# Decoder of two layers: the feed-forward's SiLU written through tanh, with the gate copied out by ScalarE and two multiplies on VectorE

## The edit

SiLU(g) = g * sigmoid(g) = 0.5 * g * (1 + tanh(g / 2)). ScalarE writes tanh of the scaled gate, then copies the unscaled gate out of the same bank, and only then releases it. VectorE makes (tanh + 1) * gate, and then multiplies this by the up bank and by one row factor 0.5 * (amax/127)^2 that holds both scales and the half.

```diff
-        finv = sb("finv", [P, 2])
+        fhalf = sb("fhalf", [P, 2])
+        fcube = sb("fcube", [P, 2])
         sg = sb("sg", [P, 2, 512])
+        gate = sb("gate", [P, 2, 512])
...
                     if v >= 2:
-                        result(act, "up", (v - 2) // 4, (v - 2) % 4)
+                        act.wait_ge(f_half, v - 1)
                     act.wait_ge(f_gate, v + 1)
-                    act.activation(sg[:, k % 2, :], pS[0], ACT.Silu,
-                                   scale=finv[:, k // 2:k // 2 + 1]).then_inc(f_silu, 1)
+                    act.activation(sg[:, k % 2, :], pS[0], ACT.Tanh, scale=fhalf[:, k // 2:k // 2 + 1])
+                    act.activation(gate[:, k % 2, :], pS[0], ACT.Copy).then_inc(f_silu, 1)
...
-                    dve.tensor_scalar(finv[:, :], amax[:, :], 1.0 / 127.0, None, ALU.mult).then_inc(f_step, 1)
+                    dve.scalar_tensor_tensor(fcube[:, :], amax[:, :], 0.5 / 127.0 ** 2, amax[:, :], ALU.mult, ALU.mult)
+                    dve.tensor_scalar(fhalf[:, :], amax[:, :], 0.5 / 127.0, None, ALU.mult).then_inc(f_step, 1)
...
+                    dve.scalar_tensor_tensor(pr[:, k % 2, :], sg[:, k % 2, :], 1.0, gate[:, k % 2, :],
+                                             ALU.add, ALU.mult).then_inc(f_half, 1)
+                    dve.wait_ge(f_half, v + 1)
                     bank, n = full(dve, "up", b, k)
-                    dve.scalar_tensor_tensor(pr[:, k % 2, :], bank[:, :], finv[:, k // 2:k // 2 + 1],
-                                             sg[:, k % 2, :], ALU.mult, ALU.mult).then_inc(gread[n], 1)
+                    dve.scalar_tensor_tensor(pr[:, k % 2, :], bank[:, :], fcube[:, k // 2:k // 2 + 1],
+                                             pr[:, k % 2, :], ALU.mult, ALU.mult).then_inc(gread[n], 1)
```

More of the change, by code:

```diff
@@ L274, in build @@
         f_silu = sem("f_gate_read")
+        f_half = sem("f_gate_times_one_plus_tanh")
         f_part = sem("f_down_part_done")
```

## The program it belongs to

```python
xq = activation_quant(rms_norm(x))        # s = 127 / max|x|; clip(round(s * x), -128, 127) / s
g = jax.nn.silu(ternary_matmul(xq, W_g))  # ternary_matmul(x, w) = x @ sign(w).T
u = ternary_matmul(xq, W_u)
p = g * u
return ternary_matmul(p, W_d)
```

## Baseline

| what | before |
| --- | --- |
| time, median of 3 (lowest to highest) | 768.91 us (765.95 to 770.3) |
| the profiled execution: its time, its span | 767.79 us, 765.9 us |
| busy over the span: TensorE, VectorE, ScalarE, GpSimd | 691.5, 436.0, 280.3, 190.9 us |
| from 120 to 240 us: TensorE, VectorE, ScalarE (sum of twelve windows) | 106.1, 76.0, 62.3 us |
| table loads of ScalarE, 1283 ns each | 18; of these 7 ahead of the feed-forward's SiLU (L1489), 4 ahead of the turned Exp (L1388), 2 ahead of the gated softmax's Exp (L1478), 1 ahead of the wide attention's first Exp (L1378, at 240.14 us) |
| SiLUs of the feed-forward (L1489) | 16, the first at 129.6 us, the last at 232.3 us |

### Its profile

The page is one execution under the profiler, slowest core; times in us unless marked ns, Lnnn a source line. Parts: engine busy times, 40 slices in busy tenths (PEclk is TensorE's granted clock), DMA queues, the critical chain, the costliest instruction groups (busy, mean ns, idle before and its releaser), DMA issues. The chain is left out here.

```text
span 765.9 us, 13139 instructions
## 1 busy us (share of the span) xinstructions
PE 691.5 (90%) x4615; PEld 541.0 (71%) x4658; DVE 436.0 (57%) x951; ACT 280.3 (37%) x639; POOL 190.9 (25%) x226
## 2 busy tenths in 40 slices
PE   8898887889999999998998998799887999999992
PEld 6555564556677889887887897545555688888882
DVE  1333576667854454653554555444662377777777
ACT  4033634964525251550470342113344422222220
POOL 4011101231212250440350332230011124334421
PEclk9999998999999999999999999997998999999997
DMA  6998610001120100110010020643330001211201
GB/s 197 211 325 207 143 23 2 1 16 40 71 75 1 28 21 26 38 36 1 22 56 0 1 43 15 155 121 66 77 68 2 1 22 41 62 41 41 58 4 55
DMA packets 36750, 46.23 MB, mean 60 GB/s; under 512 B 4192, under 2 KB 28640, under 8 KB 36704
## 3 DMA queue, kind: packets, MB, share of 16 engines
q1 hardware_dynamic: 36192, 45.49, 22.4%
q10 hardware_dynamic: 512, 0.13, 0.1%
HBM read 31.78 MB, written 13.63 MB: 59 GB/s over the span
## 5 line engine op out<-in xcount | busy, mean ns | idle before, releaser
L1678 DVE TENSOR_REDUCE nmx<-pS 128x4 f32<-128x1024 f32 (+1 forms) x48 | 58.7, 1224 | 95.6 <-PE pS L537 95.6
L1388 ACT ACTIVATE pbuf<-pTO 128x1024 f32<-128x1024 f32 x48 | 49.1, 1023 | 111.4 <-PE pTO L557 111.4
L1225 POOL TENSOR_TENSOR pbuf<-pbuf,rinv 128x512 f32<-128x512 f32 x48 | 49.9, 1040 | 149.3 <-DVE rinv L1721 149.3
L1378 ACT ACTIVATE pbuf<-pS,nmax 128x128 f32<-128x128 f32 (+1 forms) x128 | 52.3, 418 | 91.7 <-DVE nmax L1715 91.5
L1231 POOL TENSOR_TENSOR rstd<-veps,mhalf 128x2 f32<-128x2 f32 x24 | 17.2, 718 | 201.7 <-DVE veps L1743 201.7
L1511 ACT ACTIVATE sg<-pS 128x512 f32<-128x512 f32 x34 | 20.3, 597 | 103.8 <-PE pTO L796 52.6
L996 PEld LDWEIGHTS pG<-wr,hid 128*128 128x128 f32 x408 | 53.3, 191 | 5.0 <-issue 2.5
L996 PE MATMUL pG<-wr,hid 128*128 128x256 f32 x408 | 54.4, 283 | 2.2 <-DVE X L2081 2.2
L2081 DVE SCALAR_TENSOR_TENSOR X<-pG,cwe,X 128x256 f32<-128x256 f32 x136 | 56.2, 475 | 0.0
L796 PE MATMUL pS<-XTr,wr 128*128 128x512 f32 x204 | 54.2, 402 | 0.0
L948 PE MATMUL pG<-stk,qr 128*128 128x512 f32 x192 | 51.5, 407 | 2.2 <-DVE X L2003 2.2
(11 more groups left out here) (206 smaller groups left out, 1439.2 us busy)
## 6 DMA issues: line engine op xcount, KB each, us to landing
stk<-qk_stacks SPq DMA_DIRECT2D x64, 192.0 KB, 4.4
wqkv<-in_wexp SPq DMA_DIRECT2D x17, 384.0 KB, 3.1
qk_stacks<-kr SPq DMA_DIRECT2D x8, 512.0 KB, 3.3
qk_stacks<-qr SPq DMA_DIRECT2D x8, 512.0 KB, 4.7
ww<-in_wwide SPq DMA_DIRECT2D x8, 512.0 KB, 3.7
qk_stacks<-kr SPq DMA_DIRECT2D x8, 256.0 KB, 2.2
qk_stacks<-qr SPq DMA_DIRECT2D x8, 256.0 KB, 3.7
X<-in_x SPq DMA_DIRECT2D x4, 256.0 KB, 3.0
```

The source lines that it names most:

```text
L1225: pool.tensor_tensor(v, v, rinv[:, u % N_P, 0:n].unsqueeze(2).broadcast_to(list(v.shape)), ALU.mult).then_inc(normed.sem, 1)
L1378: e = act.activation(dst[:, h, :], src[:, h, :], ACT.Exp, bias=nmax[:, u % N_P, h:h + 1], accum_out=rsum[:, u % N_P, h:h + 1])
L1388: act.activation(pexp[:, n % N_E, :, :], pTT[:, :, :], ACT.Exp).then_inc(n_exp.sem, 1)
L1678: dve.reduce_max(dst, pSS[:, :, :].rearrange("p e (h k) -> p e h k", h=4 if kind == "first" else 2), AX.X, negate=True).then_inc(n_max.sem, 1)
```

## Expected

TensorE's one long interleaved program, with short waits on ScalarE or VectorE, was taken as the path. Gains of 1.5 + 1 us against about 2 lost made near 0.5 us; predicted 768.0 us, range 763.0 to 771.5.

## Measured

Change in run time: +1.8%.

| what | before | after |
| --- | --- | --- |
| time, median (lowest to highest) of four runs each | 769.3 us (765.95 to 770.3) | 775.56 us (772.34 to 778.88) |
| ratio to before, 95% interval | | 1.018 [1.0118, 1.0242] |
| span of the profiled execution | 765.9 us | 770.5 us |
| TensorE, from the first gate matmul to the first wide score | 129.19 to 238.28: 109.09 us | 128.16 to 242.41: 114.25 us |

The ratio is a figure for undisturbed runs alone and cannot be formed again from the eight times behind this table, whose medians give 1.008. The last row is the stretch that the change touches: it became 5.2 us longer. The stretch starts 1.0 us earlier in the trace after, before the first Tanh, copy or added multiply; the granted clock from 60 to 80 us was 0.91 there before and 1.00 after. The span grew by 4.6 us.

The account below looks back on a forecast made before the run.

Parts of the forecast that it names:

- all 14 table loads would go: ScalarE's alternating Exp and Silu: if the first table also holds Tanh, 14 table loads go, 18.0 us of ScalarE.
- the copies would take some 9 us of ScalarE: Sixteen added copies out of the gate's bank on ScalarE, 0.60 us each, some 9 us with overlap.
- the multiplies would cost 11 to 12 us of VectorE: Sixteen added multiplies on VectorE, each about 0.7 us, 11 to 12 us in all.
- A gain of 1 to 2 us: Around 131 to 142 us ScalarE is packed; shorter work there gives back perhaps 1 to 2 us.
- The gain of about 1 us at 240 us: A table load right before the first wide Exp leaves TensorE idle 1.3 us; its removal gains about 1 us.
- the term for the lost stretches in the second and third batch: Around 169 to 181 and 200 to 213 us, added multiplies delay VectorE's product by 0.7 to 1.4 us each stretch.
- The other side that the forecast named: ScalarE the limit in all three batches: 5.3 us of waits and 1.3 us at 240 us go; about 762.3 us.

## Review

### Why the prediction was wrong

The main cause of the loss is the added multiply on VectorE, sixteen instructions of 0.69 us that stand ahead of the product for which TensorE waits. With Tanh and that multiply, but no copy, the kernel took 1.014 [1.0051, 1.023] of before; with Tanh and the copy, but no second multiply, 0.9934 [0.9887, 0.9981]. The forecast was 768.0 us (763.0 to 771.5), nearly no change; measured were 775.56 us, 1.018 of before, outside the range. In the stretch that the change touches, from the first gate matmul to the first wide score, the forecast's terms made about 0.5 us less; the traces show 114.25 us against 109.09, so 5.2 us more.

- That all 14 table loads would go was right: 18 loads became 4, because Tanh needed no load beside Exp. The saved 18.0 us of ScalarE were not on TensorE's path in full: with Tanh alone in the place of SiLU the time was 0.9979 [0.9922, 1.0036] of before.
- That the copies would take some 9 us of ScalarE was right (9.5 us), and that they are off the path was shown by the run with Tanh and copy alone (0.9934).
- That the multiplies would cost 11 to 12 us of VectorE was right (16 of 0.69 us), and that they would stand in the chain in front of TensorE too.
- A gain of 1 to 2 us was counted in the first batch, where ScalarE is packed (131 to 142 us). With Tanh alone it is there: TensorE reached the first batch's fourth gate 15.83 us after its first, where the kernel before took 17.08. In the changed kernel it did not come (17.04 us). TensorE reached the third gate 1.2 us earlier, but then waited 2.78 us for the product where it had waited 0.41: here too VectorE had two more multiplies to do first.
- The gain of about 1 us at 240 us was taken back within 3 us: one wide score came without its wait of 0.95 us, and the next waited 1.49 us for ScalarE where it had waited 0.37.
- The step that failed is the term for the lost stretches in the second and third batch, "0.7 to 1.4 us each", about 2 us in all. In the third batch alone 4.9 us were lost. TensorE's wait for the product grew by 2.3 us, from 1.66 to 3.95: 0.7 us is the multiply in front of this product, 0.7 us VectorE's lag from the multiply of the unit before, measured as the start of the gated softmax's scaling against TensorE's gate, and 0.8 us came from GpSimd: the first of its two long subtractions now began 0.34 us ahead of the gated softmax's scale-and-add on VectorE, where it had begun 0.39 us behind it, and the scale-and-add took 2.78 us instead of 1.94. With those subtractions held back it took 0.88 us and the wait was 2.69 us.
- The other 2.6 us of the third batch were in no term: behind the longer wait TensorE's granted clock was at 1.2 GHz from about 203 to 210 us, and eight matmuls took 3.62 instead of 1.89 us. With fillers (matmuls whose result nobody reads) in the changed kernel's waits the clock stayed at 2.4 GHz there, the same matmuls took 1.89 us, and the kernel was at 1.0051 [1.0008, 1.0094] of before. The trace of the kernel before had shown such a fall behind a wait of 2.8 us at 172 us, and the forecast read it as a wait only.
- In the second batch the wait grew from 2.8 to 3.3 us, and this cost nothing in the end: in the kernel before the clock fell behind it, in both traces of the changed kernel it did not. With fillers in the waits of both kernels, so that the clock falls behind neither wait in either, the changed kernel was 1.4 us behind at the third batch's first gate and 3.8 us in the whole stretch (111.93 us against 108.14). The fillers took 2.32 us off the changed kernel's stretch and 0.95 us off that of before. So 3.8 of the 5.2 us are delay, where the forecast had about 2 us lost against 2.5 us gained, and the remaining 1.4 us are the clock, which it had at nothing.
- The other side that the forecast named, a freed ScalarE that takes the time to 762 us, asked for ScalarE to be the limit, so that the waits of TensorE go. Not even without the added multiply did they go: with Tanh alone TensorE's up projections waited 4.4 us for VectorE's product, where they had waited 3.2, and the stretch was 0.9 us shorter (108.17 us), not 6.6.

Not settled is the size of the whole. The touched stretch explains 5.2 and 4.8 us in the two traces of the changed kernel, near the 6.3 us between the medians, while the ratios of 1.018 and 1.0149 speak of more. The granted clock moves the time of one and the same kernel by more than this: in 38 executions the kernel before had spans from 754.5 us at a mean clock of 0.988 to 770.4 us at 0.966. At the one mean clock that both kernels show, 0.973, the changed kernel's spans were 769.0, 769.6 and 770.5 us and those of before 765.2, 767.0 and 767.0 us, 3.3 us apart in the mean; the two kernels with fillers, ten executions each at a mean clock of 0.982, lay 3.6 us apart by their medians (765.4 and 761.76 us). Both are near the 3.8 us of the stretch. The stretches that the change doesn't touch vary with the clock: from the last wide score to the first expert matmul (the second layer's cross-attention) it took 141.6 us in the trace of before, 142.4 and 147.0 us in those of the changed kernel, 142.3 us with Tanh and multiply, and 135.2 to 139.2 us in the five others. Whether a later arrival there makes a fall of the clock likelier, or chance does, was not tested.

### What to carry to other kernels

Work saved on one engine counts only where that engine's result ends a wait; here 18 us of ScalarE were worth nothing that shows in the time (0.9979 [0.9922, 1.0036] with Tanh alone), and 11 us of VectorE cost 5 us of the touched stretch, since the one stood mostly beside the chain and the other in it. When a change lengthens a wait of TensorE by even a microsecond or two, look in the windows at the granted clock behind that wait, and give the slower work a term of its own in the sum; here it was 2.6 us behind one wait. To price the change without the clock, keep TensorE busy in the waits of both kernels and compare these. A product of two operands in SBUF on VectorE should be checked against what GpSimd runs at that time.

### What the runs showed of the hardware that was not expected

VectorE's scale-and-add with two operands from SBUF (two instructions of 128x256) took 0.88 us where GpSimd was idle and 2.78 us beside two GpSimd subtractions of 1.43 and 1.44 us; held apart they took 0.88 us again, and the added multiply, which then met the subtraction, took 1.32 instead of 0.68 us. The Trainium skill ("SBUF — State Buffer", section "Who interferes with whom") says that a VectorE instruction with two SBUF inputs contends with a GpSimd instruction that reads SBUF; these rows agree.

The fall of the clock did not follow the length of the wait: behind a wait of 2.81 us in the second batch it fell in the kernel before, behind one of 3.33 us at the same place it did not in two traces of the changed kernel. In the third batch it fell behind 3.95 us in both of these, and behind 2.69 us with GpSimd's subtractions held back.
